# A state-space scan with a sign-weight FFN: first group added in two halves, first columns on VectorE, first tile's units closer

## The diff under test

The first group's adding DMA becomes two of 512 KB, one after each of its pairs, with a semaphore each; the product that reuses that buffer waits for its own half only. The first columns of a step are computed for all 16 states by two small VectorE instructions (128x16) into `dA0`, and ScalarE copies two of them per pair into `Bu`. SA falls from 20 to 18, and the spacing of the first tile's units from 2.45 to 2.2 scans (so that of the others rises from 1.949 to 1.985).

```diff
--- before.py
+++ after.py
@@ -34,8 +34,8 @@
 NFB = 3
 NWR = 4
 NLD = 3
-GAP0 = 2.45
-SA = NDC + 4
+GAP0 = 2.2
+SA = NDC + 2
 GAP = (NPOS + 12 - UPT * GAP0) / (NU - UPT)
 
 
...
@@ -588,22 +588,6 @@
                         act.activation(wslot(a)[:, i * 1024:(i + 1) * 1024], buf, AF.Sign,
                                        saturate=False).then_inc(s_sg, 1)
 
-                for back, half in ((9, 0), (-4, 1)):
-                    s, o = divmod(h + back, 32)
-                    if o == 0 and 0 <= s < STEPS and s // NDC % SEQ:
-                        k, c = divmod(s, NDC)
-                        if half and c:
-                            continue
-                        lo, hi = (half * N // 2, (half + 1) * N // 2) if c == 0 else (0, N)
-                        act.wait_ge(s_u, s + 1)
-                        if c == 0:
-                            act.wait_ge(s_bct[2 * half], 16 * (k + 1))
-                        b = (s % 2) * N
-                        act.activation(q0[:, b + lo:b + hi],
-                                       bct[:, 0:N * TT].rearrange("p (n t) -> p n t", n=N)[
-                                           :, lo:hi, 0], AF.Identity,
-                                       scale=uslot(s)[:, 0:1]).then_inc(s_q0, 1)
-
                 P, o = divmod(h + 5, 4)
                 if o == 0 and 0 <= P < NP + 2:
                     if P >= 2:
@@ -625,21 +609,11 @@
                     act.copy(by_state(pair_bank(P))[:, :, 0], cv_sb[:, 3:5]).then_inc(s_dA, 1)
                     if s // NDC % SEQ:
                         k, c = divmod(s, NDC)
-                        c = s % NDC
                         if j in (0, 4):
-                            act.wait_ge(s_dA0, carried_steps(s))
-                            act.wait_ge(s_q0, first_no(s, 2 * j))
-                        if j == 0:
-                            act.wait_ge(s_st, st_no(PPS * (s - NDC) + 7))
-                            if s < NDC + SA:
-                                act.wait_ge(s_st0, 3 * (s - NDC) + 3)
-                        for e in range(2):
-                            n = 2 * j + e
-                            o = P % LB * 1024 + e * TT
-                            f = (s % 2) * N + n
-                            act.activation(Bu[:, o:o + 1], st[:, c * N + n:c * N + n + 1],
-                                           AF.Identity, scale=dA0[:, f:f + 1],
-                                           bias=q0[:, f:f + 1]).then_inc(s_put, 1)
+                            act.wait_ge(s_first, first_no(s, 2 * j))
+                        f = (s % 2) * N + 2 * j
+                        act.copy(by_state(Bu[:, P % LB * 1024:(P % LB + 1) * 1024])[:, :, 0],
+                                 dA0[:, f:f + 2]).then_inc(s_put, 1)
 
                 s, o = divmod(h - 1, 32)
                 if o == 0 and 0 <= s < STEPS:
@@ -693,7 +667,7 @@
                     dve.wait_ge(s_dA, 3 * P + 3)
                     dve.wait_ge(s_Bu, P + 1)
                     if k % SEQ:
-                        dve.wait_ge(s_put, N * (carried_steps(s) - 1) + 2 * j + 2)
+                        dve.wait_ge(s_put, PPS * (carried_steps(s) - 1) + j + 1)
                     bank = pair_bank(P)
                     dve.tensor_tensor_scan(bank, bank, Bu[:, b * 1024:(b + 1) * 1024], 0.0,
                                            ALU.mult, ALU.add).then_inc(s_scan, 1)
@@ -710,6 +684,8 @@
                         if s < SA:
                             if j == 5 and s:
                                 dve.wait_ge(*group_free(3 * s - 1))
+                        elif (3 * s + i - 2) % 3 == 0 and 3 * s + i - 2 >= 3 * SA:
+                            dve.wait_ge(s_dpair[j % 2], 16 * (s - SA + 1))
                         elif j % 2 == 0:
                             dve.wait_ge(*group_free(3 * s + i - 2))
                     if c == 0 and j in (0, 1, 4):
@@ -744,6 +720,31 @@
                                              dsos[:, c:c + 1], zslot(s),
                                              ALU.mult, ALU.add).then_inc(s_oadd, 1)
 
+                for back, half in ((11, 0), (-5, 1)):
+                    s, o = divmod(h + back, 32)
+                    if o == 0 and 0 <= s < STEPS and s // NDC % SEQ:
+                        k, c = divmod(s, NDC)
+                        if half and c:
+                            continue
+                        lo, hi = (half * N // 2, (half + 1) * N // 2) if c == 0 else (0, N)
+                        d0 = dA0[:, (s % 2) * N:(s % 2 + 1) * N]
+                        if half == 0:
+                            dve.wait_ge(s_dA0, carried_steps(s))
+                            dve.wait_ge(s_st, st_no(PPS * (s - NDC) + 7))
+                            if s < NDC + SA:
+                                dve.wait_ge(s_st0, 3 * (s - NDC) + 3)
+                            dve.tensor_tensor(d0, d0, st[:, c * N:(c + 1) * N],
+                                              ALU.mult).then_inc(s_cp, 1)
+                            dve.wait_ge(s_u, s + 1)
+                            dve.wait_ge(s_cp, carried_steps(s))
+                        if c == 0:
+                            dve.wait_ge(s_bct[2 * half], 16 * (k + 1))
+                        dve.scalar_tensor_tensor(
+                            d0[:, lo:hi],
+                            bct[:, 0:N * TT].rearrange("p (n t) -> p n t", n=N)[:, lo:hi, 0],
+                            uslot(s)[:, 0:1], d0[:, lo:hi], ALU.mult,
+                            ALU.add).then_inc(s_first, 1)
+
                 s, o = divmod(h - 6, 32)
                 if o == 0 and 0 <= s < STEPS:
                     dve.wait_ge(s_dx, s + 1)
...
@@ -830,14 +831,18 @@
                                        gslot(s, j // 2 - 1)[:, j % 2 * 1024:(j % 2 + 1) * 1024],
                                        ALU.add).then_inc(s_padd, 1)
 
-                s, o = divmod(h - 13, 32)
-                if o == 0 and SA <= s < STEPS:
-                    pool.wait_ge(s_w, 8 * s + 4)
-                    pool.dma_start(aslot(s), gslot(s, 0), accum_op=ALU.add).then_inc(s_dadd[0], 16)
+                for at, e in ((9, 0), (13, 1)):
+                    s, o = divmod(h - at, 32)
+                    if o == 0 and SA <= s < STEPS:
+                        pool.wait_ge(s_w, 8 * s + 3 + e)
+                        pool.dma_start(aslot(s)[:, e * 1024:(e + 1) * 1024],
+                                       gslot(s, 0)[:, e * 1024:(e + 1) * 1024],
+                                       accum_op=ALU.add).then_inc(s_dpair[e], 16)
                 s, o = divmod(h - 25, 32)
                 if o == 0 and SA <= s < STEPS:
                     pool.wait_ge(s_w, 8 * s + 6)
-                    pool.wait_ge(s_dadd[0], 16 * (s - SA + 1))
+                    for e in range(2):
+                        pool.wait_ge(s_dpair[e], 16 * (s - SA + 1))
                     pool.dma_start(aslot(s), gslot(s, 1), accum_op=ALU.add).then_inc(s_dadd[1], 16)
                 s, o = divmod(h - 37, 32)
                 if o == 0 and SA <= s < STEPS:
...
```

More of the change, by code:

```diff
@@ L205, in build_nc @@
         dA0 = sb("dA0", [128, 2 * N], F32)
-        q0 = sb("q0", [128, 2 * N], F32)
         wr = sb("wr", [128, NWR * 2048], FP8)
@@ L266, in build_nc @@
         s_zf = [sem("s_zf0"), sem("s_zf1")]
-        s_dadd = [sem(f"s_dadd{i}") for i in range(3)]
+        s_dpair = [sem("s_dpair0"), sem("s_dpair1")]
+        s_dadd = [None, sem("s_dadd1"), sem("s_dadd2")]
         s_xT, s_prj, s_dmm, s_mm = sem("s_xT"), sem("s_prj"), sem("s_dmm"), sem("s_mm")
@@ L282, in build_nc @@
         s_t, s_oadd = sem("s_t"), sem("s_oadd")
-        s_q0, s_dx = sem("s_q0"), sem("s_dx")
+        s_cp, s_first, s_dx = sem("s_cp"), sem("s_first"), sem("s_dx")
         s_wcast, s_lnsum, s_lnvar, s_lnnmr = (sem("s_wcast"), sem("s_lnsum"), sem("s_lnvar"),
@@ L797, in gpsimd_program @@
                         if (s - 2) // NDC % SEQ:
-                            pool.wait_ge(s_q0, first_no(s - 2, N - 1))
+                            pool.wait_ge(s_first, first_no(s - 2, N - 1))
                     pool.tensor_tensor(uslot(s), dslot(s), xslot(s), ALU.mult).then_inc(s_u, 1)
@@ L931, in sync_program @@
                     if (k - 1) % SEQ:
-                        sp.wait_ge(s_q0, first_no(NDC * k - 1, N - 1))
+                        sp.wait_ge(s_first, first_no(NDC * k - 1, N - 1))
                     load_bct(k, 0, 8, 0)
@@ L1002, in sync_program @@
                 sp.wait_ge(s_os[i], 16 * (STEPS // 2))
-            for i in range(3):
-                sp.wait_ge(s_dadd[i], 16 * (STEPS - SA))
+            for i in range(2):
+                sp.wait_ge(s_dpair[i], 16 * (STEPS - SA))
+                sp.wait_ge(s_dadd[i + 1], 16 * (STEPS - SA))
         sync_program()
```

## What the kernel has to compute

```python
xn = layernorm(x)                                  # x: 16 x 2048 x 2048, float32; 2 sequences a core
xz = xn @ W_xproj.T                                # 160 = 128 (delta_r) + 16 (B) + 16 (C)
delta = softplus(delta_r @ W_dt.T + b_dt)          # T x 2048
dA = exp(delta * A); Bu = delta * B * xn           # T x 2048 channels x 16 states
h[t] = dA[t] * h[t-1] + Bu[t]                      # along the 2048 tokens
y = sum over 16 states of h * C, + xn * D_param
f = (relu((xn @ sign(up).T) * up_scale) @ sign(down).T) * down_scale * output_scale
out = x + y + f                                    # hidden width 8192
```

## Where the time went without the edit

| | before |
|---|---|
| median of 3 runs (lowest to highest) | 4353.93 us (4298.58 to 4743.91) |
| the profiled execution: its time / span of its slowest core | 4305.73 us / 4304.7 us |
| spans of the 8 cores | 4278.6 to 4304.7 us |
| PE / DVE / ACT / POOL busy | 89% / 88% / 72% / 78% |
| DMA | 1028.63 MB, mean 239 GB/s |
| queue of the adding DMAs (q0) | 46656 packets, 339.76 MB, 40.6% of 16 engines |

### Profiler output for the unedited kernel

One profiled execution on the slowest core, in us unless ns is written; L12 is line 12 of the kernel. 1 busy time (PEld: TensorE's weight loads), 2 busy tenths in 40 slices (PEclk: granted clock), 3 DMA queues, 4 the chain that ended last, 5 costly groups with the idle time before them and its releaser, 6 DMA issues.

```text
span 4304.7 us, 67349 instructions; the slowest of 8 cores (4278.6 to 4304.7 us)
## 1 busy us (share of the span) xinstructions
PE 3813.5 (89%) x18048; PEld 1723.5 (40%) x18048; DVE 3782.3 (88%) x2449; ACT 3083.8 (72%) x7247; POOL 3336.3 (78%) x1950
## 2 busy tenths in 40 slices
PE   3677776699999999999998999989999999989998
PEld 1223332244444444444443444434444344434443
DVE  2988898888898998989988999889888899989997
ACT  3888777888758886688755775478765887667753
POOL 1778787788778887788877887778877788878886
PEclk8989899899999999999999999999999999999999
DMA  6888899888999899998999989988899989998898
GB/s 200 236 265 259 262 315 288 268 204 220 246 262 246 211 229 244 261 233 210 233 267 242 226 222 239 281 222 215 220 246 259 226 218 236 251 245 199 212 235 205
DMA packets 405737, 1028.63 MB, mean 239 GB/s; under 512 B 107216, under 2 KB 107376, under 8 KB 359280
## 3 DMA queue, kind: packets, MB, share of 16 engines
q1 hardware_dynamic: 357264, 681.97, 49.4%
q0 software_dynamic: 46656, 339.76, 40.6%
q10 hardware_dynamic: 1440, 2.58, 0.2%
HBM read 566.72 MB, written 117.70 MB: 159 GB/s over the span
## 4 chain that ended last, share of the span: by engine, by line
DVE 26%; DMA 20%; PE 18%; issue 17%; ACT 12%; POOL 5%; SPq 1%; DVEq 1%; ACTq 1%; POOLq 0%
DVE ps_h L698 20%; PE ps_f L451 16%; DMA acc<-w_t 15%; ACT ps_h L622 3%; POOL Bu L816 2%; DMA wr<-scr_w 2%; ACT Bu L640 2%; DVE w_t L733 2%; ACT wr L588 2%; DVE ps_h L728 1%; DVE xq L751 1%; DVE zf L743 1%; ACT delta L525 1%; ACT hid L665 1%; ACT delta L528 1%
## 5 line engine op out<-in xcount | busy, mean ns | idle before, releaser
L816 POOL TENSOR_TENSOR Bu<-u,bct 128x1022 f32<-128x1022 f32 (+1 forms) x1024 | 2275.9, 2228 | 840.4 <-DVE ps_h L698 837.9
L698 DVE TENSOR_TENSOR_SCAN ps_h<-ps_h,Bu 128x1024 f32<-128x1024 f32 x1024 | 2343.9, 2289 | 152.3 <-ACT Bu L640 76.3
L451 PE MATMUL ps_f<-xn,wr 128*128 128x512 bf16 x8192 | 1860.1, 388 | 194.3 <-ACT wr L588 120.4
L451 PE MATMUL ps_f<-hid,wr 128*128 128x512 bf16 x8192 | 1853.3, 386 | 182.4 <-ACT wr L588 111.7
L622 ACT ACTIVATE ps_h<-delta,negA 128x511 f32<-128x511 f32 x2048 | 1328.7, 680 | 403.2 <-DVE w_t L733 221.8
L451 PEld LDWEIGHTS ps_f<-xn,wr 128*128 128x128 fp8e4 x8192 | 805.9, 99 | 1210.9 <-issue 314.4
L451 PEld LDWEIGHTS ps_f<-hid,wr 128*128 128x128 fp8e4 x8192 | 804.0, 99 | 1194.8 <-issue 297.0
L733 DVE TENSOR_TENSOR w_t<-ps_h,bct 128x1024 f32<-128x1024 f32 x708 | 867.3, 1225 | 222.3 <-DMA acc<-w_t 158.5
L640 ACT ACTIVATE Bu<-st,q,dA 128x1 f32<-128x1 f32 x1536 | 508.3, 378 | 0.0
L613 ACT COPY st<-ps_h 128x2 f32<-128x2 f32 x708 | 109.3, 154 | 537.8 <-DVE w_t L733 458.6
L665 ACT ACTIVATE hid<-ps_f,usc_sb 128x512 bf16<-128x512 f32 x512 | 342.6, 670 | 24.6 <-PE ps_f L451 24.5
(11 more groups left out here) (68 smaller groups left out, 1447.6 us busy)
## 6 DMA issues: line engine op xcount, KB each, us to landing
acc<-w_t POOLq DMA_DIRECT2D x324, 1024.0 KB, 8.9
wr<-scr_w SPq DMA_DIRECT2D x896, 256.0 KB, 5.9
ld<-w SPq DMA_DIRECT2D x129, 512.0 KB, 7.9
ld<-x SPq DMA_DIRECT2D x98, 512.0 KB, 7.3
hid<-w SPq DMA_DIRECT2D x64, 512.0 KB, 6.9
xq<-xt SPq DMA_DIRECT2D x128, 256.0 KB, 6.5
scr_w<-wr SPq DMA_DIRECT2D x128, 256.0 KB, 8.3
scr_y<-xq SPq DMA_DIRECT2D x128, 256.0 KB, 6.7
```

Of the source, the lines that this page charges most:

```text
L451: ins = pe.matmul(ps_f[:, b * 512:(b + 1) * 512], wslot(m)[:, i * 128:(i + 1) * 128], rhs, start=(i == 0 and (j < NJ or q == 0)), stop=(i ...
L698: dve.tensor_tensor_scan(bank, bank, Bu[:, b * 1024:(b + 1) * 1024], 0.0, ALU.mult, ALU.add).then_inc(s_scan, 1)
L816: pool.tensor_tensor(by_state(Bu[:, b * 1024:(b + 1) * 1024])[:, :, t0:TT], uslot(s)[:, t0:TT].unsqueeze(1).to_broadcast([128, 2, TT - t0] ...
```

## Expected

VectorE sets the pace, TensorE and the DMA engines close behind. 158 + 75 + 10 - 58 = 185 us at most; about 60%, 115 us, off 4304.7 gives 4190 us, range 4110 to 4285.

## Timing with the edit

New time over old: 1.0406, so slower.

| | before | after |
|---|---|---|
| median of 3 runs (lowest to highest) | 4353.93 us (4298.58 to 4743.91) | 4497.66 us (4497.14 to 4511.50) |
| span of the slowest core in the profiled execution | 4304.7 us | 4496.1 us |
| spans of the 8 cores | 4278.6 to 4304.7 us | 4473.7 to 4496.1 us |
| PE / DVE / ACT / POOL busy | 89% / 88% / 72% / 78% | 85% / 91% / 60% / 76% |
| DVE busy us, idle us (span less busy) | 3782.3, 522.4 | 4086.9, 409.2 |

The changed kernel is slower: ratio 1.0406, 95% interval 1.0242 to 1.057.

A forecast was written before the change was run, and what follows sets the result against it.

The forecast's parts named there:

- the price of VectorE's two small instructions: VectorE, 96 steps: two small instructions with the wait between them cost 0.6 us a step, 58 us in all.
- The removed waits: On VectorE, waits for adding DMAs and first columns: 158 + 75 us in a 185 us sum, about 60% taken.
- The wait for adding DMAs: VectorE at pair 6, about once a step: earlier halves remove the wait for the first group's buffer, 158 us.
- TensorE needs nearly 30 us a step itself: TensorE, each step: with transfers slowing as the pace rises, the reason to take about 60% of 185 us.
- The wait for first columns: VectorE waiting for first columns: 23.0 us per 1000 us, about 75 us over the carried tiles, removed.
- The term of 10 us: Steps 18 and 19: they lose their extra additions, about 10 us gained.
- The rival that was named: DMA engines the real limit: halves and denser first tile lengthen weight loads and adding DMAs; 4350 us, slower given 0.07.

## Looking back

### Why the prediction was wrong

Forecast was 4190 us, 2.7% faster than the 4304.7 us span; measured were 4497.66 us and a ratio of 1.0406.

**The main cause, and the step that failed: the price of VectorE's two small instructions.** The prediction took 0.6 us a step for them, 58 us in all, from a copy of two columns that took 0.16 us. They took 317.9 us. The 128x16 product has both inputs in SBUF, and while GpSimd works it does not run: 2769 ns each on average, ending 0.03 to 0.05 us after the end of a GpSimd instruction in all 90 cases over 1 us. The copy that served as the measure has one input, in PSUM; VectorE's big instructions, the scan and the products, take one input from PSUM and one from SBUF. Among VectorE's instructions in the trace of the kernel before none reads two tensors from SBUF (a scalar for each partition not counted), so no row gave a price for that, and that is what should have stopped the estimate. Runs show the cause outright: moving the first columns alone costs 4.5% (1.0349 to 1.0545); the product in one fixed place has a median of 4606 ns with both inputs in SBUF (one execution) and 171 ns with one in PSUM; with both small instructions reading one input from PSUM, and all else of the change kept, the kernel takes 0.9941 (0.9898 to 0.9985) of the time before.

The Trainium skill, page "SBUF — State Buffer", section "Who interferes with whom", states that a DVE instruction with two SBUF inputs contends with a GpSimd instruction that reads SBUF, as its second input comes through the shared read interface. The trace agrees: the product waited out fold, Bu and addition, all of which read SBUF, for 3.68 us, and the form with a PSUM input did not wait.

**Why so long a wait for 16 columns.** It depends on GpSimd's backlog, not on the instruction. At the chosen place, after pair 5, GpSimd often has the fold of the step's sums (about 2.6 us), a Bu (2.4 us) and an addition (1.5 us) back to back. In 42 of the 96 steps the product starts in the fold and ends after the addition, in 32 it starts in the Bu and ends after the addition, and in 20 it ends with the instruction that it met. Placed 1.0 us earlier it met the fold in 81 steps and took a median of 4.6 us instead of 3.1.

**The removed waits were priced at 60% of their length; they were worth far less.** The wait for adding DMAs was taken as 158 us to be gained, as if all of it were that of the product that reuses the first group's buffer. Of it 108.9 us were; the other 49.6 us stood before the product of pair 4, which needs the last group of the step before and which the halves do not touch. The first part did go to nothing with the halves alone, though a half of 512 KB landed in 9.6 us, no sooner than the 8.9 us of the whole 1 MB, so the gain has to be that of the earlier issue and the separate wait. The wait as a whole fell from 158.5 to 54.7 us. The time fell by 0.4% (ratio 0.9961, 0.9923 to 0.9999), about 17 us of some 4300, and by the interval 0 to 33 us, for 104 us of wait. The prediction said that TensorE needs nearly 30 us a step itself, but took only 40% off for it and for slower transfers. With the halves alone VectorE's waits for ScalarE grew by 73.5 us; ScalarE in turn waited 43.4 instead of 20.5 us per 1000 us for the TensorE product that delta is computed from, TensorE waited 126.1 instead of 95.2 us for weights, and TensorE's share of the chain that ended last rose from 18 to 30%. This is read from the waits of one execution of each kernel; no run took work from TensorE or from the weight transfers, so that they are the next limit is likely and not shown. With both small instructions reading one input from PSUM, the whole change brought 0.6%, about 25 us and not 115, which the intervals do not tell from the halves alone.

**The wait for first columns** was taken as 75 us to be gained. It fell from 76.3 to 21.6 us in the changed kernel, whose VectorE was slowed elsewhere. With both small instructions reading one input from PSUM it stood at 90.6 us, though ScalarE was only 63% busy, against 72% before. So it had not been the work of the first columns that made ScalarE late.

**The term of 10 us** for the two steps that lose their extra additions, when the adding DMAs start at step 18 and not 20, fits: by the two profiles VectorE's instructions there lost about 9 us of busy time.

**The rival that was named**, DMA engines as the limit at 4350 us, had the right sign and the wrong mechanism. With halves, denser first tile and SA = 18 (the first step whose groups go by adding DMA) but the first columns on ScalarE, the one execution that can be compared took 4282.58 us, beside 4295.40 to 4311.81 us of the kernel before. Weight loads of the first tile did get slower: they landed in 10.0 us in the changed kernel instead of 7.9 us. But with both small instructions reading one input from PSUM they landed in 11.6 us, and that kernel was no slower than the one before. The 2.2 spacing and SA = 18 were not tried alone.

### What to carry to other kernels

Before giving VectorE a small instruction, look where its inputs lie: with two in SBUF beside a busy GpSimd, price it by the work that GpSimd has queued at that place, not by its size, or keep one input in PSUM. A duration far above an instruction's size with no idle time before it is a wait that the profile counts as work: lay its end beside the ends on the other engine. And a wait on an engine whose neighbours are as busy is not worth its length: from 2400 to 3000 us of the kernel before, TensorE was 94% busy and the DMA engines 92%, and taking 104 us of wait from VectorE gave about 17 us.

### What the runs showed of the hardware

- The wait need not end with the GpSimd instruction that runs when the product arrives. In the example it spans the ends of two (2034.83 and 2036.91 us) and ends with the third (2038.12 us), where GpSimd pauses. The records tell which ends it passes over: there GpSimd's next instruction is recorded as starting 0.20 to 0.34 us before the last one's end (116 times within the waits of the changed kernel). In 74 products the wait ended where GpSimd paused for over 2.8 us, and in 20 where its next instruction was recorded as starting only 0.04 to 0.05 us before the end, as here at 1971.53 us (VectorE first, then GpSimd). Why GpSimd starts closer or less close behind itself is open.

```profile
1970.52 1.05 DVE L736 TENSOR_TENSOR dA<-dA,st 128x16 f32<-128x16 f32 x1
1971.67 1.12 DVE L742 SCALAR_TENSOR_TENSOR dA<-bct,u,dA 128x16 f32<-128x16 bf16 x1
```

```profile
1969.41 2.12 POOL L817 TENSOR_TENSOR Bu<-u,bct 128x1022 f32<-128x1022 f32 x1 [1.25 <-DVE ps_h L672]
1971.50 1.26 POOL L865 TENSOR_TENSOR xq<-xq,acc 128x512 f32<-128x512 f32 x1
```

- The instruction behind the blocked one is short when it falls into GpSimd's pause (0.24 us, after all 74 products that ended at one) and waits in its turn when GpSimd goes on (over 1 us, after all 20 that did not). When the first is made free, the second takes the wait on (2854 ns median, ratio 1.0378). Two neighbours of this kind must be mended together.
